# A ring of single PSUM banks for maxima and wide tiles, one bank for small tiles, and small tiles in the even slots

**Profile.** The page is one execution under the profiler, slowest core; times in us unless marked ns, Lnnn a source line. Parts: engine busy times, 40 slices in busy tenths (PEclk is TensorE's granted clock), DMA queues, the critical chain, the costliest instruction groups (busy, mean ns, idle before and its releaser), DMA issues.

```text
span 682.5 us, 10883 instructions
## 1 busy us (share of the span) xinstructions
PE 526.0 (77%) x3444; PEld 265.1 (39%) x3444; DVE 496.3 (73%) x828; ACT 432.0 (63%) x723; POOL 220.2 (32%) x270
## 2 busy tenths in 40 slices
PE   0848557587888888988888889888898888877671
PEld 0814222133444444444444444444444444433220
DVE  5586787677677777777777777777777677757965
ACT  2525406558477767776777677667767676766871
POOL 3417757700123312331233123302321331123544
PEclk9968957989899999999999999999999999979975
DMA  9707644232213423343332234232342433301703
GB/s 269 233 7 229 180 140 111 84 104 69 72 55 112 121 67 98 95 111 98 94 106 86 74 102 127 62 87 64 113 119 68 112 84 91 88 30 46 220 16 108
DMA packets 69798, 70.83 MB, mean 104 GB/s; under 512 B 15984, under 2 KB 49008, under 8 KB 69744
## 3 DMA queue, kind: packets, MB, share of 16 engines
q1 hardware_dynamic: 65136, 60.65, 32.2%
q0 software_dynamic: 4608, 9.51, 4.2%
HBM read 45.85 MB, written 23.74 MB: 102 GB/s over the span
## 4 chain that ended last, share of the span: by engine, by line
PE 50%; DVE 22%; POOL 9%; issue 7%; DMA 4%; SPq 4%; ACT 3%; POOLq 0%; DVEq 0%
PE ps L1030 15%; DVE neg_max L815 15%; PE ps L967 13%; PE ps L1007 10%; POOL x_slots L564 9%; PE ps L1018 9%; DMA b_rows<-in_b_experts 2%; DVE h_f L840 2%; PE ps L908 1%; ACT probs L668 1%; DVE att L870 1%; SPq L426 1%; DMA xs<-in_x 1%; DMA x_slots<-xn,slots 1%; DVE xnT L861 1%
## 5 line engine op out<-in xcount | busy, mean ns | idle before, releaser
L668 ACT ACTIVATE probs<-ps 128x512 f32<-128x512 f32 x512 | 277.8, 595 | 185.5 <-PE ps L974 185.1
L815 DVE TENSOR_REDUCE neg_max<-ps 128x2 f32<-128x1024 f32 x256 | 312.6, 1225 | 61.4 <-PE ps L967 52.4
L967 PE MATMUL ps<-k_rot,q_stack 32*128 32x512 f32 x512 | 133.9, 521 | 53.4 <-DVE neg_max L815 28.2
L1030 PE MATMUL ps<-probs,v_pair 128*32 128x512 f32 x1024 | 143.3, 633 | 1.2 <-ACT probs L668 1.2
L974 PE MATMUL ps<-q_stack,k_rot 32*128 32x512 f32 x512 | 133.2, 515 | 2.1 <-ACT probs L668 2.1
L1018 PE MATMUL ps<-scratch,h_f 128*128 128x128 f32 x640 | 94.3, 292 | 32.7 <-DVE neg_max L815 26.5
L967 PEld LDWEIGHTS ps<-k_rot,q_stack 32*128 32x128 f32 x512 | 50.9, 191 | 176.4 <-issue 96.6
L1018 PEld LDWEIGHTS ps<-scratch,h_f 128*128 128x128 f32 x640 | 79.6, 195 | 54.2 <-DVE neg_max L815 35.9
L585 POOL TENSOR_TENSOR att<-att,o_tmp 128x128 f32<-128x128 f32 x31 | 14.8, 477 | 243.9 <-DVE o_tmp L834 243.8
L576 POOL DMA_INDIRECT y_tokens<-y_rows,y_ids x80 | 78.1, 976 | 33.4 <-issue 18.3
L1007 PE MATMUL ps<-x_cols,scratch 128*128 128x256 f32 x320 | 83.2, 398 | 1.5 <-ACT x_cols L681 0.9
(11 more groups left out here) (101 smaller groups left out, 391.6 us busy)
## 6 DMA issues: line engine op xcount, KB each, us to landing
scratch<-in_w_experts SPq DMA_DIRECT2D x80, 256.0 KB, 2.5
x_slots<-pads SPq DMA_DIRECT2D x20, 260.0 KB, 5.4
x_rows<-x_slots SPq DMA_DIRECT2D x20, 260.0 KB, 3.0
q_stack<-q_rows SPq DMA_DIRECT2D x128, 36.0 KB
q_rows<-q_split SPq DMA_DIRECT2D x16, 256.0 KB
b_rows<-in_b_experts SPq DMA_DIRECT2D x40, 64.0 KB
xs<-in_x SPq DMA_DIRECT2D x8, 256.0 KB, 4.6
k_rows<-k_split SPq DMA_DIRECT2D x16, 128.0 KB
```

The costliest lines, as they stand in the source:

```text
L668: A.activation(probs[:, t % 8, :], ps[:, scalar_bank("exp", t), :], ACT.Exp, scale=SCALE)\
L815: V.tensor_reduce(neg_max[:, u % 2, 4 * j + c:4 * j + c + 5:4], ps[:, bank:bank + 2, :], AX.X, ALU.max, negate=True).then_inc(vector_free, 1)
L967: ins = T.matmul(ps[:, bank + j - j0, :], q_stack[r, u % 4, P * c:P * (c + 1)], k_rot[r, u // 2 % 3, :], start=True, stop=True)
L1030: ins = T.matmul(ps[32 * j:32 * j + 32, 7, :], v_pair[:, u // 2 % 2, c, VW * j:VW * j + 32], probs[:, 4 * (c % 2) + j, :], start=(c == 0), ...
```

**Old kernel.**

| What | Before |
|---|---|
| Median of three runs | 682.98 us |
| The profiled execution's own time | 684.34 us |
| Its span | 682.5 us |
| Busy TensorE matmuls | 526.0 us (77%) |
| Busy VectorE | 496.3 us (73%) |
| Busy ScalarE | 432.0 us (63%) |
| Busy GpSimd | 220.2 us (32%) |
| Shares of the chain that ended last | PE 50%, DVE 22%, POOL 9%, issue 7% |

**Computes.**

```python
xn = layernorm(x)
q, k, v = xn @ Wq, xn @ Wk, xn @ Wv             # 16 query heads, 8 key/value heads of width 8
a_dot = softmax(q4 @ k4.T * scale) @ v4          # per batch and head, 512 x 512 scores
sigma_q = elu(q)
a_mem = (sigma_q @ memory) / (sigma_q @ memory_norm)
s = a_dot * (1 - w) + a_mem * w                  # w = sigmoid(memory_weight)
val, idx = top_k(xn @ router_w.T, 2)
f = sum over the two experts e of softmax(val)[e] * (gelu(xn @ w1[e].T + b1[e]) @ w2[e].T + b2[e])
out = x + s * silu(f)
```

**Change tried.**

- Maxima are taken from one 128 x 512 tile at a time, each in a bank of its own, with banks 0 to 2 as a ring of three that the hidden tiles share.
- Turned maxima, turned outputs and results all use bank 3, one after the other.
- The turned maxima move from offset -3 to -4 and the outputs from 9 to 10 (from odd slots to even ones); LEAD goes from 11 to 13, and the loop is one slot longer.
- `o_tmp` has three copies in place of one.
- At the end, the final combination takes one batch a slot from slot 238 on, where it took one every second slot from 240 on, and GpSimd's last additions move from behind the loop into its slots. The second half of an expert's weights and some loads of keys and queries are asked for some slots earlier.

The diff, cut to its core:

```diff
-LEAD = 11
-LAST = PAIRS + 2
+LEAD = 13
+LAST = PAIRS + 3
-RELOAD, FINAL = 230, 240
+RELOAD, FINAL = 230, 238
...
 def vector_bank(*item):
 
-    return 2 * (VECTOR[item] % 2)
+    return VECTOR[item] % 3
...
-        o_tmp = sb("o_tmp", [P, TPB, 4, DH])
+        o_tmp = sb("o_tmp", [P, 3, TPB, 4, DH])
...
+            def last_sum(b):
+
+                r = slice(b * TPB, (b + 1) * TPB)
+                pool.wait_ge(f_prod, b + 1)
+                pool.tensor_tensor(att[:, r, :], att[:, r, :], xs[:, r, :], ALU.add).then_inc(fin_ready, 1)
+
             def slot(k):
-                u = unit_at(k, 9)
+                b = k - 3 - FINAL
+                if 0 <= b < BATCH - 1:
+                    last_sum(b)
+                u = unit_at(k, 10)
...
-                    u, c, j = pair_at(i)
-                    bank = vector_bank("maxima", i)
-                    dve.wait_ge(vector_full, VECTOR["maxima", i] + 1)
-                    V.tensor_reduce(neg_max[:, u % 2, 4 * j + c:4 * j + c + 5:4], ps[:, bank:bank + 2, :], AX.X, ALU.max,
-                                    negate=True).then_inc(vector_free, 1)
-                u = unit_at(k, -3)
+                    u, c, j0 = pair_at(i)
+                    for j in (j0, j0 + 1):
+                        t = 2 * i + j - j0
+                        dve.wait_ge(vector_full, VECTOR["maxima", t] + 1)
+                        V.tensor_reduce(neg_max[:, u % 2, 4 * j + c:4 * j + c + 1], ps[:, vector_bank("maxima", t), :],
+                                        AX.X, ALU.max, negate=True).then_inc(vector_free, 1)
+                u = unit_at(k, -4)
...
             def free_vector(*item):
 
-                if VECTOR[item] >= 2:
-                    pe.wait_ge(vector_free, VECTOR[item] - 1)
+                if VECTOR[item] >= 3:
+                    pe.wait_ge(vector_free, VECTOR[item] - 2)
+
+            def free_small(*item):
+
+                if SMALL[item] >= 1:
+                    pe.wait_ge(small_free, SMALL[item])
...
-                    free_vector("maxima", i)
+                    free_vector("maxima", 2 * i + 1)
...
-                pe.wait_ge(vector_free, VECTOR["maxima", 8 * u + 7] + 1)
-                free_vector("turned maxima", u)
+                pe.wait_ge(vector_free, VECTOR["maxima", 16 * u + 15] + 1)
+                free_small("turned maxima", u)
...
-                free_vector("result", n, q)
+                free_small("result", n, q)
```

More of the change, by code:

```diff
@@ L168, in second_part_at @@
     for n in range(BLOCKS):
-        t = MOE_FIRST + MOE_STEP * n + 2
+        t = MOE_FIRST + MOE_STEP * n - 1
         if k == t + (6 - t) % 8:
@@ L175, in readers @@
 def readers():
-    vector, scalar = {}, {}
+    vector, small, scalar = {}, {}, {}
     for k in range(-LEAD, LAST):
         if has_pair(k + LEAD):
-            vector["maxima", k + LEAD] = len(vector)
+            for j in range(2):
+                vector["maxima", 2 * (k + LEAD) + j] = len(vector)
         if has_pair(k):
@@ L183, in readers @@
                 scalar["exp", 2 * k + j] = len(scalar)
-        u = unit_at(k, -3)
+        u = unit_at(k, -4)
         if u is not None:
-            vector["turned maxima", u] = len(vector)
-        u = unit_at(k, 9)
+            small["turned maxima", u] = len(small)
+        u = unit_at(k, 10)
         if u is not None:
-            vector["output", u] = len(vector)
+            small["output", u] = len(small)
         n = block_at(k, 0)
@@ L198, in readers @@
         if nq is not None:
-            vector["result", *nq] = len(vector)
-    return vector, scalar
-VECTOR, SCALAR = readers()
+            small["result", *nq] = len(small)
+    return vector, small, scalar
+VECTOR, SMALL, SCALAR = readers()
 def vector_bank(*item):
-    return 2 * (VECTOR[item] % 2)
+    return VECTOR[item] % 3
 def scalar_bank(*item):
@@ L344, in build @@
         vector_full, vector_free = sem("vector_full"), sem("vector_free")
+        small_full, small_free = sem("small_full"), sem("small_free")
         scalar_full, scalar_free = sem("scalar_full"), sem("scalar_free")
@@ L453, in second_part @@
                 if n >= 2:
-                    sp.wait_ge(vector_free, VECTOR["result", n - 2, 3] + 1)
+                    sp.wait_ge(small_free, SMALL["result", n - 2, 3] + 1)
                 for h in range(2):
@@ L463, in maxima_rows @@
             def maxima_rows(u):
-                sp.wait_ge(vector_free, VECTOR["turned maxima", u] + 1)
+                sp.wait_ge(small_free, SMALL["turned maxima", u] + 1)
                 for row, part in ((24, m_hi), (25, m_lo)):
@@ L483, in slot @@
                     sp.wait_ge(k_psum, BATCH)
-                if k in (RELOAD, RELOAD + 8):
-                    for b in range(4 * (k > RELOAD), 4 + 4 * (k > RELOAD)):
+                if k in (RELOAD, RELOAD + 4):
+                    for b in range(k - RELOAD, k - RELOAD + 4):
                         for i, tiles in enumerate((y_first, y_second)):
@@ L506, in _ @@
             for k in range(-LEAD, LAST):
-                if k == -2:
+                if k == -5:
                     load_keys(1)
@@ L567, in result_rows @@
             def result_rows(n):
-                pool.wait_ge(vector_free, VECTOR["result", n, 3] + 1)
+                pool.wait_ge(small_free, SMALL["result", n, 3] + 1)
                 pool.tensor_copy(y_ids[:, n % 2, :], x_rows[:, n % 4, :, TOKEN]).then_inc(y_ids_ready, 1)
@@ L578, in result_rows @@
                                             in_=y_rows[:, q, :], in_offset=None).then_inc(y_stored, 16)
+            def last_sum(b):
+                r = slice(b * TPB, (b + 1) * TPB)
+                pool.wait_ge(f_prod, b + 1)
+                pool.tensor_tensor(att[:, r, :], att[:, r, :], xs[:, r, :], ALU.add).then_inc(fin_ready, 1)
             def slot(k):
-                u = unit_at(k, 9)
+                b = k - 3 - FINAL
+                if 0 <= b < BATCH - 1:
+                    last_sum(b)
+                u = unit_at(k, 10)
                 if u is not None and u < UNITS - 1:
-                    pool.wait_ge(vector_free, VECTOR["output", u] + 1)
+                    pool.wait_ge(small_free, SMALL["output", u] + 1)
                     part = unit_columns(u)
-                    pool.tensor_tensor(part, part, o_tmp[:], ALU.add).then_inc(att_ready, 1)
+                    pool.tensor_tensor(part, part, o_tmp[:, u % 3], ALU.add).then_inc(att_ready, 1)
                     if u % 2 == 1 and has_unit(u + 3):
@@ L591, in slot @@
                     result_rows(nq[0])
-                if FINAL <= k + 4 and (k - FINAL) % 2 == 0 and (k + 4 - FINAL) // 2 < BATCH:
-                    b = (k + 4 - FINAL) // 2
+                b = k + 2 - FINAL
+                if 0 <= b < BATCH:
                     r = slice(b * TPB, (b + 1) * TPB)
@@ L600, in _ @@
                 slot(k)
[L602 to L605, removed]
         @block.scalar
@@ L673, in slot @@
                     if u >= 1:
-                        act.wait_ge(vector_full, VECTOR["output", u - 1] + 1)
+                        act.wait_ge(small_full, SMALL["output", u - 1] + 1)
                     A.copy(pv_sb[:], ps[:, 7, :]).then_inc(pv_copied, 1)
@@ L681, in slot @@
                     A.copy(x_cols[:], ps[:, scalar_bank("rows", n), :]).then_inc(scalar_free, 1)
-                if k >= FINAL and (k - FINAL) % 2 == 0 and (k - FINAL) // 2 < BATCH:
-                    b = (k - FINAL) // 2
+                b = k - FINAL
+                if 0 <= b < BATCH:
                     r = slice(b * TPB, (b + 1) * TPB)
@@ L818, in slot @@
+                u = unit_at(k, -4)
                 if u is not None:
-                    bank = vector_bank("turned maxima", u)
-                    dve.wait_ge(vector_full, VECTOR["turned maxima", u] + 1)
+                    dve.wait_ge(small_full, SMALL["turned maxima", u] + 1)
                     if u >= 1:
                         dve.wait_ge(m_rows, 32 * u)
-                    V.tensor_copy(m_hi[:], ps[0:16, bank, 0:P]).then_inc(m_hi_ready, 1)
+                    V.tensor_copy(m_hi[:], ps[0:16, 3, 0:P]).then_inc(m_hi_ready, 1)
@@ L824, in slot @@
                     dve.wait_ge(m_hi_ready, u + 1)
-                    V.tensor_tensor(m_lo[:], ps[0:16, bank, 0:P], m_hi[:].bitcast(F32), ALU.subtract).then_inc(vector_free, 1)
-                u = unit_at(k, 9)
+                    V.tensor_tensor(m_lo[:], ps[0:16, 3, 0:P], m_hi[:].bitcast(F32), ALU.subtract).then_inc(small_free, 1)
+                u = unit_at(k, 10)
                 if u is not None:
-                    dve.wait_ge(vector_full, VECTOR["output", u] + 1)
-                    o = ps[:, vector_bank("output", u), :].rearrange("p (t j d) -> p t j d", t=TPB, j=4)
+                    dve.wait_ge(small_full, SMALL["output", u] + 1)
+                    o = ps[:, 3, :].rearrange("p (t j d) -> p t j d", t=TPB, j=4)
@@ L830, in slot @@
                     V.reciprocal(rden[:], o[:, :, :, DH]).then_inc(o_chain, 1)
```

(38 more changed lines are left out.)

**Effect.** Faster: a run takes 5.9% less time than it did.

The kernel after takes 644.88 us (median of four runs, 642.12 to 647.26); the runs of before that belong to it have a median of 685.17 us. The ratio is 0.9414, with a 95% interval of 0.934 to 0.9487: 40 us faster.

The account below looks back on a forecast made before the run. TensorE (429 of 510 us busy) and VectorE (373) were taken as nearly full. Waits gone less the split's price, 67 - 37 = 30 us, then 683 - 30 + 6 = 659; predicted 660 us, between 642 and 676.

Parts of the forecast that it names:

- The waits ahead of the results would go: Main stretch, TensorE: 26.5 us idle ahead of result matmuls goes, since small tiles in their own bank end waits for maxima.
- The waits ahead of the scores would mostly go too: Main stretch, TensorE: 24.1 us plus 5.3 us for maxima rows by DMA, idle ahead of score matmuls, can mostly go.
- a ring of three leaves less slack: Shared ring: three places give a pair of maxima half a pair of slack less.
- The 5.3 us for maxima rows by DMA: TensorE's idle time ahead of score matmuls for maxima rows coming by DMA; the rows start earlier, so most can go.
- 67 us of TensorE's waits: Main stretch: idle time ahead of results, scores, turned maxima and turned outputs that the change can touch; most can go.
- the turned outputs' 8.3: Main stretch: 8.3 us of TensorE idle ahead of turned outputs, which come a slot later behind what they need.
- The price on VectorE, 37 us, all of it coming back: VectorE: split maxima take some 1,375 ns against 1,225; 247 pairs add 37 us, all let come back as waits.
- The lead, 5 to 6 us: Longer lead: two more pairs of maxima plus split maxima on all 13, 2 x 1.4 + 13 x 0.15, about 5 us.
- The end, even or 2 us better: Kernel's end: one batch a slot and additions moved earlier, taken as even, perhaps 2 us better.

**Why the prediction was right, and where it was not.**

The forecast was 660 us, in a range of 642 to 676; the kernel took 644.88 us against 685.17 (ratio 0.9414, interval 0.934 to 0.9487).

**The main cause: the ring's grain.** In the kernel before, all tiles that VectorE reads go through two places of two PSUM banks. A turned tile (a unit's maxima or output, transposed on TensorE) that fills one bank or less takes a whole place, so the next tile needs the place of the maximum that VectorE is only beginning. A GELU comes once in a block of ten slots. Between the first GELU and the 19th the results waited 30.7 us, 24.5 of them for a maximum in 33 slots, each right behind a turned tile; after the change they wait 0.4 us, and this stretch is 44.6 us shorter. With the same four banks as one ring of four single ones, the turned tiles left in their old slots and no bank of their own, the kernel takes 640.97 us, as fast as the change; the split maxima, the longer lead, the earlier loads and the new end were kept there. With the slot moves and the longer lead alone in the old ring it takes 687.37 us, and with the split alone 693.16 us, no gain. So it is the single-bank ring that pays, with the maxima split so that each fits a bank. Two smaller parts of the change were not tried alone: the earlier load of the weights can have given the 4.0 us that results waited for it, and the three copies of `o_tmp` the 4.0 us that TensorE once waited behind it before the first GELU. (The Trainium skill, Perfetto Trace Analysis, "Identifying Performance Opportunities", says that the same gap coming back over a stretch can mean too few buffers or tiles of the wrong size. The trace agrees, with gaps of up to 1.1 us behind the turned tiles.)

**The waits ahead of the results would go: right, for a reason that was half wrong.** The prediction said that with the small tiles in a bank of their own the results no longer wait for a maximum. The 26.5 us of such waits did go. But the bank of its own is no help by itself: with that bank kept and the turned tiles put back beside the results, the results wait 39.9 us from 164 to 550 us for VectorE to take the turned tile, and the kernel takes 720.74 us. The bank and the even slots belong together; one ring of four needs neither. The reserved bank even costs: with the turned tiles in the same even slots and all four banks in one ring the kernel takes 637.31 us.

**The waits ahead of the scores would mostly go too: wrong.** The 24.1 us for maxima were 36.4 after, counted from 100 us on. Between the first GELU and the 19th they hardly changed, 14.4 and 13.4 us; from the start of the span to the first GELU they rose from 9.3 to 22.6 us. In the lead, the slots ahead of the first scores for ScalarE, a pair of score tiles came every 1.57 us, where it came every 1.13 before: it needs two of three banks and waits for the first half of the pair before it. With four banks in one ring and the turned tiles in the old slots it came every 1.20 us, and these waits were 14.5 us. The prediction saw that a ring of three leaves less slack, but gave that no price of its own. The 5.3 us for maxima rows by DMA became 7.9 us, a single wait at the end. The prediction named 67 us of TensorE's waits. Of these the results' 26.5 and about half of the turned outputs' 8.3 came; with the scores' rise the named waits fell by 16 us only.

**The price on VectorE, 37 us, all of it coming back: the step that failed most.** The prediction took 685 ns for a half rightly and added two of them. In the trace two halves end 1.29 us after the first began, where one maximum took 1.23 us; the busy time of all maxima rose by 16.9 us, not 37. And little of that lies on the path: with the split alone in the kernel before, the kernel takes 693.16 us, 0.9% or 6.3 us more. (The Trainium skill, Perfetto Trace Analysis, "Optimizing Scalar/DVE Operations", says that the profiled latency of a VectorE instruction is about twice its engine-busy overhead, as the write's acknowledgement overlaps the next instruction. The trace agrees that the end of one half overlaps the next, since 2 x 685 ns is 1.37 us and the pair takes 1.29. The same section says that where VectorE is not saturated but holds up other engines, smaller instructions may let work end sooner. Here the split alone did not bring that, and with the ring of single banks the two together did.)

**The lead, 5 to 6 us: near in size, not in its make-up.** The prediction charged two more pairs of maxima and 0.15 us for each split. The first turned maxima come 6.0 us later, 1.1 of which already stand before the first pair; the first scores for ScalarE come 7.6 us later. The larger part is the pair's 1.57 us, which the ring of three causes. By the first GELU the two kernels stand level again, at 164.41 and 164.33 us, as other waits of this part went, among them the 4.0 us behind `o_tmp`, 3.6 us for maxima rows and 4.1 us for ScalarE's probabilities.

**The end, even or 2 us better: wrong.** From the 29th copy of a unit's sums on, the kernel loses 7.7 us of its lead (48.3 to 40.6). The loads of the last expert outputs moved ahead of the maxima rows of the last unit but one in SyncE's order: the rows were ready at 587.5 us and issued at 593.8, and TensorE waits 7.9 us for them. With the second half of the loads put behind them the kernel takes 636.09 us. The wait is about half of the 15.1 us that are lost between the 29th copy and the 32nd. The rest goes with TensorE's clock: its matmuls were busy for 8.2 us more, at a granted clock of 0.65 where it was 0.87. With the wait cut, the clock was 0.71 and 7.4 us of the loss stayed; what held the clock down was not tested. Behind the last copy the change itself gains: 6.9 us to the end of the span where it took 14.3 us, as GpSimd's additions are over by then and the last product takes 0.69 us instead of 1.64.

That the time fell in the range is in part luck, as the misses have opposite signs. The prediction's sum was 67 us of waits gone, 37 back for the split and 6 for the lead, 24 us faster. Measured were 40 us, and the make-up was another: the named waits fell by 16 us, the split was charged about 30 us too much and the end about 8 to 10 us too little, and the sum has no term for the results' other waits (6 us) or for matmul time. What stays open: of the 44.6 us, 12.3 are recorded busy time of matmuls whose count did not change; the hidden matmuls give 4.1 of it, the clock by an estimate about 3, which may be in part the same time, and the rest was not traced to a cause. How the 7.6 us between the change and the ring of four in even slots are made up was not taken apart either.

**What to carry to other kernels.**

Count a ring in places, not in banks: a small tile that takes a large place halves a ring of two, and whoever stands behind it waits for the operation that has only begun. Before tiles are moved to other slots, ask who will stand behind them there; before small tiles get a single buffer of their own, ask whether two of them fall into one slot, and what the ring loses by that buffer. When loads are moved to an earlier slot, read what their queue's order then puts behind them.

**What the runs showed of the hardware that was not expected.**

Two maxima of 512 columns in a row take 1.29 us from the first start to the last end, and eight without a gap take 4.86 us (0.60 us from start to start, in the lead of the kernel with the split alone), while one alone is recorded with 0.685 us. One of 1,024 columns takes 1.23 us, and in a row they come every 1.13 us. So splitting adds 0.06 us to a pair, not the 0.15 us that the sum of two recorded times says.

After TensorE's idle 7.9 us the granted clock from 598 to 636 us was 0.54 of full, near the lower of its two levels (1.2 of 2.4 GHz); eight matmuls of probabilities and values took 1.94 us there, and 1.07 us in the main stretch. In the kernel with later loads, where that wait is 0.9 us, the clock from the 29th copy to the 32nd was still 0.71, against 0.65 with the wait and 0.87 in the kernel before.
